# Reordering the routing loop, and moving one group's shared expert behind the expert blocks

**Profiler page.** One profiled execution on the slowest core, in us unless ns is written; L12 is line 12 of the kernel. 1 busy time (PEld: TensorE's weight loads), 2 busy tenths in 40 slices (PEclk: granted clock), 3 DMA queues, 4 the chain that ended last, 5 costly groups with the idle time before them and its releaser, 6 DMA issues.

```text
span 263.9 us, 6348 instructions
## 1 busy us (share of the span) xinstructions
PE 234.0 (89%) x1787; PEld 210.0 (80%) x1792; DVE 117.0 (44%) x529; ACT 132.1 (50%) x293; POOL 165.9 (63%) x279
## 2 busy tenths in 40 slices
PE   8759959979999996789998999999999999999900
PEld 4636838848867775689998999999999999999900
DVE  4777984985885589212112222112211111047304
ACT  1584364565656433035564565556555555655500
POOL 5573677787878778855677576656655545455520
PEclk9997989999999999599999999999999999999985
DMA  5995111111111118756777777678777766899636
GB/s 166 323 425 193 33 49 44 45 51 51 44 52 41 54 39 229 188 145 176 191 205 220 227 211 216 202 220 231 213 232 222 229 208 186 226 344 388 246 94 255
DMA packets 32626, 46.95 MB, mean 178 GB/s; under 512 B 5472, under 2 KB 16480, under 8 KB 32336
## 3 DMA queue, kind: packets, MB, share of 16 engines
q1 hardware_dynamic: 27696, 37.02, 46.2%
q0 software_dynamic: 4320, 8.99, 9.5%
q10 hardware_dynamic: 576, 0.53, 0.6%
HBM read 34.43 MB, written 12.09 MB: 176 GB/s over the span
## 4 chain that ended last, share of the span: by engine, by line
PE 67%; DVE 20%; DMA 5%; issue 3%; SPq 2%; POOL 1%; DVEq 0%; ACT 0%; POOLq 0%
PE bank L955 25%; PE bank L964 23%; PE bank L891 6%; DVE stats L579 5%; PE bank L883 4%; PE bank L939 3%; DVE mv L582 2%; DVE xres L622 2%; PE bank L858 2%; DMA nT<-y_rows 2%; PE bank L832 1%; DMA xres<-in_xP 1%; DVE top_at L641 1%; DMA x_ring<-expert_rows 1%; PE bank L842 1%
## 5 line engine op out<-in xcount | busy, mean ns | idle before, releaser
L451 POOL DMA_INDIRECT y_rows<-y,dest x71 | 69.0, 971 | 54.8 <-ACT y L555 37.6
L955 PE MATMUL bank<-xT,w_ring 128*128 128x128 f32 x568 | 76.9, 280 | 2.7 <-DVE xT L790 1.7
L421 POOL DMA_INDIRECT expert_rows<-n,slot x64 | 62.8, 982 | 24.4 <-POOL spacer L427 16.6
L964 PE MATMUL bank<-w,hT 128*128 x568 | 74.7, 275 | 0.0
L955 PEld LDWEIGHTS bank<-xT,w_ring 128*128 128x128 f32 x568 | 70.6, 196 | 3.4 <-DVE xT L790 2.2
L964 PEld LDWEIGHTS bank<-w,hT 128*128 128x128 f32 x568 | 69.0, 192 | 0.0
L549 ACT ACTIVATE hT<-bank 128x512 f32<-128x512 f32 x71 | 42.4, 597 | 44.2 <-PE bank L955 43.9
L790 DVE COPY xT<-bank 128x512 f32<-128x512 f32 (+1 forms) x18 | 12.3, 684 | 98.0 <-PE bank L939 98.0
L891 PEld LDWEIGHTS bank<-sw,sT 128*128 128x128 f32 x256 | 33.7, 197 | 10.5 <-issue 10.5
L555 ACT ACTIVATE y<-bank,gate 128x128 f32<-128x128 f32 x71 | 26.1, 368 | 21.6 <-PE bank L964 21.6
L891 PE MATMUL bank<-sw,sT 128*128 128x128 f32 x256 | 34.7, 282 | 0.0
(11 more groups left out here) (123 smaller groups left out, 198.4 us busy)
## 6 DMA issues: line engine op xcount, KB each, us to landing
w_ring<-in_w1T SPq DMA_DIRECT2D x71, 256.0 KB, 3.5
x_ring<-expert_rows SPq DMA_DIRECT2D x71, 66.0 KB, 2.5
w<-in_w2T SPq DMA_DIRECT2D x2, 1024.0 KB, 12.2
kT<-y_rows SPq DMA_DIRECT2D x8, 256.0 KB, 7.1
nT<-y_rows SPq DMA_DIRECT2D x8, 256.0 KB, 4.8
out<-xres SPq DMA_DIRECT2D x8, 256.0 KB
xres<-in_xP SPq DMA_DIRECT2D x3, 512.0 KB, 6.6
kT<-in_ctxT SPq DMA_DIRECT2D x3, 512.0 KB, 7.3
```

The lines of the kernel that those rows point to most:

```text
L421: pool.indirect_dma_start(out=x_dram[:, :], out_offset=bass.IndirectOffsetOnAxis(ap=slot[:, i, k:k + 1], axis=0), in_=n[:, i, :], in_offse ...
L451: pool.indirect_dma_start(out=y_dram[:, :], out_offset=bass.IndirectOffsetOnAxis(ap=dest[:, b:b + 1], axis=0), in_=y[:, j], in_offset=None ...
L955: last = pe.matmul(ps_up[b % UP_SLOTS][:, cols], w1_ring[:, b % W_RING, cols], xT[:, s % X_SETS, i * P:(i + 1) * P], start=True, stop=True)
L964: last = pe.matmul(ps_y[b % 2][:, 0:D], hT[:, b % UP_SLOTS, c * P:(c + 1) * P], w2[:, ds(at + c * D, D)], start=(c == 0), stop=(c == HC - 1))
```

**Old kernel.**

| what | value |
|---|---|
| time, median of 3 runs | 266.02 us (265.6 to 266.73) |
| time of the profiled execution | 265.65 us |
| its span | 263.9 us |
| PE (matmul) busy | 234.0 us, 89% |
| DVE busy | 117.0 us, 44% |
| ACT busy | 132.1 us, 50% |
| POOL busy | 165.9 us, 63% |
| mean granted clock of TensorE | 0.959 |

**Task.**

```python
x = x + tanh(g_xattn) * _L0_xattn_ref(_layernorm(x), ctx)    # scores of ctx with itself, causal mask, times the normed x
n = _layernorm(x)
shared = silu(n @ shared_w1.T) @ shared_w2.T                 # hidden 512
top_k_gates, top_k_idx = top_k(n @ gate_w.T, 2)              # 8 experts
gates = softmax(top_k_gates)
h = einsum('td,ehd->teh', n, experts_w1)
expert_out = einsum('teh,edh->ted', silu(h), experts_w2)
x = x + tanh(g_ffn) * (shared + einsum('ted,te->td', expert_out, gates))
```

**Patch.** Second choices of five groups instead of four come in the later part (`GB` 3). Fewer shared pieces are issued in the loop and more after it. The first logits no longer follow the scores of group 3, and positions follow more pieces in odd steps. The shared expert of the last group runs behind the last block, into tiles of its own. VectorE builds the second table after the copy of the first set of rows, and SP loads two blocks' weights instead of four ahead of the first rows.

```diff
-    GB = 4
+    GB = 3
-    UNTIL = (7, 14, 20, 27, 33, 40, 46, 52)
+    UNTIL = (7, 12, 16, 21, 25, 30, 34, 39)
...
+    ps_last_up, ps_last_so = [bank[1], bank[3]], bank[0]
... SP
             def load_y(k, g):
-                sp.dma_start((kT, nT)[k][:, group(g)], y_by_token[k][:, group(g)]).then_inc(y_loaded[k][g], 16)
+                into = last_second[:, :] if k == 1 and g == GROUPS - 1 else (kT, nT)[k][:, group(g)]
+                sp.dma_start(into, y_by_token[k][:, group(g)]).then_inc(y_loaded[k][g], 16)
...
-            for b in range(SET):
+            for b in range(2):
                 load_w1(b)
             sp.wait_ge(x_scattered[0], 16 * PART_TILES[0])
             load_x(0)
-            for b in range(SET, W_RING):
+            for b in range(2, W_RING):
                 load_w1(b)
             load_x(1)
             load_x(2)
-            sp.wait_ge(end_row_done, 1)
-            sp.wait_ge(tables_done, 2)
...
-                if b < E:
-                    fill_end(b)
+                if b == 4:
+                    sp.wait_ge(end_row_done, 1)
+                if b % 2 == 0 and 0 <= b // 2 - 2 < E:
+                    fill_end(b // 2 - 2)
                 if b in set_from and set_from[b] + X_SETS < SETS:
                     if sets[set_from[b] + X_SETS][0] == FULL:
+                        sp.wait_ge(tables_done, PARTS)
                         sp.wait_ge(padded_out, 16 * (E + 1))
                         sp.wait_ge(x_scattered[1], 16 * PART_TILES[1])
                     load_x(set_from[b] + X_SETS)
                 if b == COMBINE_AT:
-                    sp.wait_ge(shared_done, GROUPS)
+                    sp.wait_ge(shared_done, GROUPS - 1)
... POOL
                 scatter_y(b)
-                if b % 4 == 3 and HELD + b // 4 < len(later):
-                    g, t = later[HELD + b // 4]
+                if b % 3 == 2 and HELD + b // 3 < len(later):
+                    g, t = later[HELD + b // 3]
                     scatter_x(g, t, 1)
... ACT (after_units: group 7's silu is left out of the loop in the same way as on TensorE)
-            after_units(range(UNITS * GROUPS, UNITS * (GROUPS + 1)))
...
+            for c in range(HC):
+                act.wait_ge(sup_psum, HC * (GROUPS - 1) + c + 1)
+                act.activation(sT[:, (GROUPS - 1) % 2, c], ps_last_up[c % 2][:, :], ACT.Silu).then_inc(sT_done, 1)
+            act.wait_ge(sdown_done, GROUPS)
+            act.activation(last_shared[:, :], ps_last_so[:, :], ACT.Copy, scale=tanh_g[:, 1:2]).then_inc(shared_out, 1)
... DVE
+            mask_scores(2)
             statistics1(3)
             for_power(first(3)).then_inc(stats1_done, 1)
-            mask_scores(2)
...
             tables_full()
-            tables_rest()
...
+            def add_last_shared():
+                dve.wait_ge(half_done, GROUPS)
+                dve.wait_ge(shared_out, GROUPS)
+                dve.tensor_tensor(xres[:, group(GROUPS - 1)], xres[:, group(GROUPS - 1)], last_shared[:, :], ALU.add)\
+                    .then_inc(shared_done, 1)
+                dve.wait_ge(shared_done, GROUPS)
...
                     evacuate_xT(set_from[b + T_AHEAD])
-                    if in_range(set_from[b + T_AHEAD] - 2):
+                    if b + T_AHEAD == 0:
+                        tables_rest()
+                    if 0 <= set_from[b + T_AHEAD] - 2 < GROUPS - 1:
                         add_shared(set_from[b + T_AHEAD] - 2)
...
             for g in range(GB, GROUPS):
+                if g == GROUPS - 1:
+                    add_last_shared()
                 add_second(g)
... PE
-                    if j % 2 == 0 and in_range(g):
+                    if j % 2 == 0 and in_range(g) and g < GROUPS - 1:
...
             score(0)
+            keep_warm(8)
             score(1)
...
                 transpose_n(s)
-                if in_range(s + 3):
+                if s == 0:
+                    keep_warm(4)
+                elif in_range(s + 3):
                     score(s + 3)
                 else:
                     shared_units(some[:1])
                 logits(s)
+                if s == 0:
+                    score(3)
...
-                early = 5 if s % 2 == 1 and in_range(s + 2) else 3
+                early = 7 if s % 2 == 1 and in_range(s + 2) else 3
...
-            shared_units(range(UNITS * GROUPS, UNITS * (GROUPS + 1)))
             transpose_rows(1)
-            pe.wait_ge(shared_out, GROUPS)
+            pe.wait_ge(shared_out, GROUPS - 1)
...
+            last = GROUPS - 1
+            for c in range(HC):
+                at_least(pe, sT_done, HC * last + c - 1)
+                pe.matmul(ps_last_up[c % 2][:, :], sw1[:, c * P:(c + 1) * P], nT[:, group(last)], start=True, stop=True)\
+                    .then_inc(sup_psum, 1)
+            pe.wait_ge(sT_done, HC * GROUPS)
+            for t in range(G):
+                cols = slice(t * P, (t + 1) * P)
+                for c in range(HC):
+                    done = pe.matmul(ps_last_so[:, cols], sT[:, last % 2, c, cols], sw2[:, c * D:(c + 1) * D],
+                                     start=(c == 0), stop=(c == HC - 1))
+            done.then_inc(sdown_done, 1)
```

More of the change, by code:

```diff
@@ L134, in flamingo_gated_moe @@
         count = sb("count", [P, PARTS * E])
+        last_shared = sb("last_shared", [P, GW])
+        last_second = sb("last_second", [P, GW])
         rows_i = sb("rows_i", [P, SEGMENTS], i32)
@@ L805, in add_second @@
                 dve.wait_ge(y_loaded[1][g], 16)
-                dve.tensor_tensor(xres[:, group(g)], xres[:, group(g)], nT[:, group(g)], ALU.add).then_inc(out_done, 1)
+                rows_in = last_second[:, :] if g == GROUPS - 1 else nT[:, group(g)]
+                dve.tensor_tensor(xres[:, group(g)], xres[:, group(g)], rows_in, ALU.add).then_inc(out_done, 1)
+            def add_last_shared():
[4 more added lines that the diff above has]
+                dve.wait_ge(shared_done, GROUPS)
             for b in range(-T_AHEAD, USED):
```

**Effect.** Slower: a run takes 2.8% more time than it did.

| what | before | after |
|---|---|---|
| time, median of 10 runs | 265.94 us (264.62 to 269.33) | 273.34 us (271.39 to 275.44) |
| ratio, with its 95% interval | | 1.028 (1.0235 to 1.0325) |
| span of the profiled execution | 263.9 us | 271.7 us |

The change made the kernel slower by 2.8%, where 2.4% less was forecast. The span grew by 7.8 us, and three terms give it. TensorE's third up matmul, from which on the blocks follow one another, starts at 110.39 us instead of 117.34: 6.95 us won. From there to the end of the last down matmul, 256.31 us against 250.92, it is 145.92 us instead of 133.58: 12.34 us lost. And from there to the end of the span it is 15.39 us instead of 12.98: 2.41 us lost.

The account below looks back on a forecast made before the run. Routing (vector and tensor engine by turns) was taken to bind until 92 us, a full tensor engine from 117.34 to 249 us. Sum: 14.4 - 4 - 2 - 1 - 1.2, about 6.2 us gained: 259.5 us, range 255.0 to 263.5.

Parts of the forecast that it names:

- 14.4 us won ahead of the blocks: Before the expert blocks: gain from a steady part beginning near 103 us instead of 117.34 us.
- the other side: Whole kernel: loop gives only 3 us, VectorE binding it, new waits come in full; near 268 us; slower had 0.06.
- The table: Between first and second copy of rows: building the 31-block table there makes block 4's matmuls wait about 4 us.
- the scatter: Behind block 23: last second-choice scatter stands there, block 31's weights are issued behind it; about 2 us more.
- the lowered clock: In the blocks, after the two new stops: pieces at a lowered clock cost 1 us.
- the first logits: Routing loop: first logits no longer stand behind group 3's scores, about 2.5 us off the path.
- the shared pieces taken out: Routing loop: two pieces, 3.3 us between positions and next transposes, leave, and similar ones in later steps; up to 9 us.
- GpSimd bound: Before the blocks: GpSimd then binds; with four scatters fewer, 1.44 us each, the last rows land about 9 us earlier.
- The 21 pieces behind the counts: After the loop: 21 shared pieces of 0.88 us stand behind the counts and end near 99 us, after the rows.
- the last group's pieces: Ahead of the blocks: the last group's shared pieces, 3.68 us, leave the front.
- full clock for the first two blocks: Start of the blocks: full clock there helps the steady part begin near 103 us; no separate size given.
- The tail: After the blocks: loads and stores five groups instead of four, plus 1.2 us.

**Why the prediction was wrong.**

The prediction was 259.5 us, a gain of 6.2; the kernel lost 7.4. Its sum had 14.4 us won ahead of the blocks, 8.2 lost later. Measured: 6.95 won, 14.75 lost (12.34 in the blocks, 2.41 in the tail). Nearest came the other side that it named, a loop that gives only 3 us while the waits come in full, but that too ended near 268 us; a slower kernel had a chance of 0.06.

The main cause of the measured slowdown is two new waits inside the expert blocks. VectorE builds the second table between the first and second copy of rows, which held block 4 back; and SP waits for a second-choice scatter behind block 23 before it issues the weights of block 31. With both taken away (the table built ahead of the blocks, the scatters packed up to block 15) and all else of the change kept, the kernel took 267.85 us, 1.0025 times the kernel before (0.9975 to 1.0075), against 1.028 for the change: 6.8 us of the 7.4 us lost.

- **The two waits were named, with too small a price.** The table was priced at 4 us, the scatter at 2, the lowered clock at 1. In the chain of waits the stop ahead of block 4 is 3.8 us (3.65 in the timeline) and the slow matmuls behind it cost 1.7 more; the stop ahead of block 31 is 3.3 us and the slow matmuls 1.9 more: 10.7 us instead of 7. The scatter alone, moved sooner, gave back 5.1 us. The table alone, moved ahead, gave back only 2.8, since other stops came in its place.
- **The gain ahead of the blocks was the step that failed most: 14.4 us forecast, 6.95 measured.** The loop was to end up to 11.5 us sooner (2.5 from the first logits, up to 9 from the shared pieces taken out), until GpSimd bound. The last positions came at 86.98 us instead of 90.66, 3.7 us sooner, and GpSimd did not bind the loop: it waited 1.38 and 3.23 us for groups 4 and 5. The 21 pieces behind the counts, which were to end near 99 us, then ran to 106.85, and the first transposes followed them at once. So the blocks' first matmuls came only 0.49 us sooner, at 108.07 instead of 108.56. The other 6.46 us came behind that: the last group's pieces gone from that place (3.68 us) and full clock for the first two blocks (1.74), both of which the prediction had right, and about 1 us less of waiting.
- **Why the loop gave so little.** Pieces were not what bound most of it: from 30 to 60 us the chain of waits is VectorE's for about 24 of 30 us, and was for about 21 before. The first choice did begin 1.75 us sooner, at 19.34 us, but a small copy right behind it took 1.44 us instead of 0.18 and gave most of it back: the positions of the second group came 0.5 us sooner, at 36.47. With fewer pieces behind these, the granted clock from 40 to 50 us was 0.71 on average, where it had been 0.96, and the positions of the third group came at 47.22 us, later than the 46.46 of before. With the old schedule of pieces put back alone, that clock was 0.98 and these positions came at 45.91, but the last ones at 90.38: of the 3.7 us the thinner loop gave 3.4, the rest of the edits 0.3. That kernel took 275.39 us, the same ratio (1.0278) as the change: no gain from thinning out the loop can be seen in the time, where one above 2.4 us would show.
- **What was left out of the sum: SP.** The prediction moved the start of the blocks on TensorE alone. But the weights and rows come through SP's queue, at about 0.8 us for each issue (weights before at 98.55, 99.39 and 100.19 us). Before, SP issued the first refill of the weight ring at 114.06 us, 3.3 us ahead of the third up matmul at 117.34. After, at 110.93 us, 0.5 us behind it at 110.39: the blocks moved by 7 us, SP only by 3.1. With two padding stores in every set of four blocks SP took up to 9.97 us a set where TensorE needs 7.58, so the lead did not come back. The kernel before had four and three such stores in two of its sets, which took SP 10.3 and 10.2 us, and TensorE stopped only once there, 1.02 us at 142 us. No run gave SP its lead back alone, so that the lost lead is what lets the stores bind is a reading of these traces. In the change this shows little, since the two waits stop TensorE for longer. With the waits gone TensorE stopped six times, 4.1 us in all, between 127 and 171 us; with the eight padding stores moved to ScalarE's queue as well, the kernel took 261.6 us (0.9832), 1.9 points less.
- **The reading back was left out too.** It begins at block 54 instead of 58. With it put back to block 58, on top of the three edits above, the kernel took 258.21 us (0.9734).
- **The tail was priced at 1.2 us and cost 2.4.** The last load was issued at 261.89 us and landed at 267.77, 5.88 us later, and two adds stand behind it; in the six experiments this landing took 4.26 to 5.84 us, so up to 1.6 us of the 2.4 differ from execution to execution. That the moved shared expert hides was right but for its add of 0.68 us: its result was ready at 265.09 us, and the last results landed only at 267.77.

The Trainium skill's page "DMA: Bandwidth & Descriptors" says under "Issuing engines are not separate DMA queues" that starting transfers from several engines saves only the time on the sequencer, which is usually small beside the transfer. The traces agree that this is what is saved, and show that it can still be what bounds a kernel: an issue of weights took about 0.8 us and a landing 3.4 us in the median, which moving the eight stores did not shorten (3.6 us), and yet these eight issues were worth 1.9% here.

**What to carry to other kernels.**

When the start of a stage moves forward, move every stream that feeds it by its own amount: the lead of the loads is what is left over, and a queue that needs as long a round as the engine it feeds never wins a lost lead back (8.6 to 10 us against 7.6 here). Work moved to a later place is free only if the engine that does it has no consumer waiting in that place: the table was done 2.3 us before it was needed while it stood ahead of the blocks, and cost 5.5 us of TensorE's time between the first two copies, in front of which VectorE had stood idle for 13.4 us; building it ahead again gave 2.8 us back. When two edits seem to cost, take away each and both; what they fail to add up to is the next limit.

**What the runs showed of the hardware that was not expected.**

A VectorE copy of 8 elements a partition took 1.44 us in the change and 0.18 us before. VectorE's and GpSimd's timelines after:

```profile
21.51 1.44 DVE L672 COPY counted<-so_far 128x8 bf16<-128x8 bf16 x1
```

```profile
21.16 1.75 POOL L419 MEMSET pad<- 128x1980 f32 x1
```

The copy starts inside GpSimd's memset and ends 0.04 us behind it, at 22.95 against 22.91 us; in all six experiments it took 1.38 to 1.44 us in the same place. In the kernel before the same memset ended at 22.08 us and the copy came at 23.24. No run moved the memset alone, so this is a reading of the traces. The Trainium skill's page "SBUF — State Buffer" says, under "Who interferes with whom", that a VectorE copy in a two-port mode and a GpSimd instruction exclude each other for the whole instruction; these traces agree, though none shows the copy's mode.

Fewer pieces in the loop went with a lower clock. The granted clock from 30 to 50 us, the kernel before and then the change (the clock is the first number behind the five busy times, as a share of 2.4 GHz):

```profile
30.00:40.00 10.00, 6.81 (x33) 4.75 (x33) 8.13 (x45) 4.98 (x11) 7.62 (x15) 0.87 0.14 47
40.00:50.00 10.00, 9.95 (x70) 8.44 (x70) 6.47 (x36) 6.02 (x13) 8.05 (x15) 0.96 0.15 46
```

```profile
30.00:40.00 10.00, 5.07 (x27) 3.95 (x26) 7.64 (x45) 5.91 (x14) 7.63 (x13) 0.77 0.15 49
40.00:50.00 10.00, 9.64 (x50) 7.70 (x49) 7.57 (x43) 2.75 (x6) 8.05 (x15) 0.71 0.15 47
```

TensorE stood still for 4.57 us before 36.47 us in the change, for 3.19 us in the kernel before. Behind that stop the granted clock of the change was 0.50, which is 1.2 GHz, from 36 to 44 us, and 1.00 again from 46 us; before, it was 1.00 again from 42 us. The longer stop alone is not the reason: with the old schedule of pieces put back alone it was 4.57 us too, and yet the clock was 1.00 from 42 us on and 0.98 on average from 40 to 50 us. In all six kernels with fewer pieces that average was 0.60 to 0.75, in the two with the old schedule 0.96 and 0.98. What TensorE did behind the stop differs: with the old schedule shared pieces follow the positions, and with fewer pieces it transposes and stops once more, for 0.36 us in the change. Which of the two keeps the clock down was not tried apart.
